# Two chained recurrences solved by sweeps: 32 stretches for the first layer, rounds with gates of the round before for the second

**Trace summary.** One profiled execution on the slowest core, in us unless ns is written; L12 is line 12 of the kernel. 1 busy time (PEld: TensorE's weight loads), 2 busy tenths in 40 slices (PEclk: granted clock), 3 DMA queues, 4 the chain that ended last, 5 costly groups with the idle time before them and its releaser, 6 DMA issues. The chain is left out here.

```text
span 113.9 us, 8918 instructions; the slowest of 8 cores (108.2 to 113.9 us)
## 1 busy us (share of the span) xinstructions
PE 77.4 (68%) x4105; PEld 65.8 (58%) x4105; DVE 68.0 (60%) x331; ACT 54.5 (48%) x284; POOL 0.8 (1%) x6
## 2 busy tenths in 40 slices
PE   5586974577437629999869999589995872765000
PEld 2175973466426618888668778577875762653000
DVE  0033252574347375887888787888788775544900
ACT  5012241464426426768746877477774553333100
POOL 2000000000000000000000000000000000000000
PEclk9999999999999999999999999999999999999965
DMA  3781000000000000000000000000000001011100
GB/s 60 204 244 51 0 6 0 6 9 6 3 6 6 6 0 0 0 0 0 6 0 0 3 0 3 0 0 0 0 0 0 6 17 38 6 52 52 46 12 0
DMA packets 1750, 2.41 MB, mean 21 GB/s; under 512 B 320, under 2 KB 960, under 8 KB 1728
## 3 DMA queue, kind: packets, MB, share of 16 engines
q1 hardware_dynamic: 1728, 2.10, 6.7%
HBM read 1.58 MB, written 0.52 MB: 18 GB/s over the span
## 5 line engine op out<-in xcount | busy, mean ns | idle before, releaser
L175 PE MATMUL acc<-z,w1z_sb 128*32 128x64 f32 x1312 | 27.6, 219 | 8.9 <-issue 8.2
L175 PE MATMUL acc<-h,w1h_sb 128*32 128x64 f32 x1120 | 23.8, 222 | 7.5 <-issue 3.7
L175 PEld LDWEIGHTS acc<-z,w1z_sb 128*32 128x32 f32 x1312 | 22.3, 110 | 9.9 <-issue 9.7
L382 DVE TENSOR_TENSOR gated<-gate,z 128x64 f32<-128x64 f32 x80 | 14.4, 221 | 22.6 <-ACT gate L287 22.6
L175 PE MATMUL acc<-h,wh_sb 128*32 128x64 f32 x1184 | 25.7, 226 | 3.0 <-issue 1.8
L175 PEld LDWEIGHTS acc<-h,w1h_sb 128*32 128x32 f32 x1120 | 18.0, 109 | 12.7 <-ACT h L301 8.5
L287 ACT ACTIVATE gate<-acc 128x64 f32<-128x64 f32 x82 | 13.9, 221 | 23.1 <-PE acc L175 20.1
L301 ACT ACTIVATE h<-mixed 128x64 f32<-128x64 f32 x80 | 16.8, 224 | 14.3 <-DVE mixed L385 14.3
L175 PEld LDWEIGHTS acc<-h,wh_sb 128*32 128x32 f32 x1184 | 20.2, 113 | 4.7 <-issue 3.7
L385 DVE SCALAR_TENSOR_TENSOR mixed<-h,leak,gated 128x64 f32<-128x64 f32 x70 | 16.9, 286 | 0.0
L279 ACT ACTIVATE acc<-xw 128x128 f32<-128x128 f32 x42 | 12.0, 286 | 1.8 <-DVE xw L363 1.8
(11 more groups left out here) (44 smaller groups left out, 35.4 us busy)
## 6 DMA issues: line engine op xcount, KB each, us to landing
x_cols<-x_dram SPq DMA_DIRECT2D x2, 256.0 KB, 5.3
out_dram<-out_cols SPq DMA_DIRECT2D x3, 128.0 KB, 1.8
wx_sb<-wx_dram SPq DMA_DIRECT2D x1, 256.0 KB, 3.2
wh_sb<-wh_dram SPq DMA_DIRECT2D x1, 256.0 KB, 5.7
w1z_sb<-w1z_dram SPq DMA_DIRECT2D x1, 256.0 KB, 6.0
w1h_sb<-w1h_dram SPq DMA_DIRECT2D x1, 256.0 KB, 6.2
out_dram<-out_cols SPq DMA_DIRECT2D x2, 64.0 KB, 1.6
vectors_sb<-vectors_dram SPq DMA_DIRECT2D x1, 4.0 KB, 4.5
```

The lines of the kernel that those rows point to most:

```text
L175: last = nc.tensor.matmul(out[QUAD * j:QUAD * (j + 1)], w[:, c, o * P + QUAD * j:o * P + QUAD * (j + 1)], rows, start=start, stop=False, s ...
L382: nc.vector.tensor_tensor(gated[:, u % 2, c, :], gate[:, c, :], z[:, u % STEPS, c, :], ALU.mult).then_inc(gated_ready, 1)
```

**Starting point.**

- device time, median of 3: 116.39 us
- span of the profiled execution, its slowest core: 113.9 us
- PE / ACT / DVE / POOL busy: 77.4 / 54.5 / 68.0 / 0.8 us
- instructions of PE (matmul) / ACT / DVE / POOL: 4105 / 284 / 331 / 6
- last tanh of the second layer: starts at 105.64 us, 0.42 us for both halves
- flag for the repair loop (line 427): starts at 108.70 us

**Reference program.**

```python
# x: (4, 512, 256); cond_1024: (4, 256)
def layer0(x, h0, Wx, Wh, b):            # h = tanh(x_t @ Wx + b + h @ Wh)
    xw = einsum('ntd,dh->nth', x, Wx) + b
    step = lambda h, xw_t: tanh(xw_t + h @ Wh)
    ...
def layer1(h, z, W, b, alpha):           # Wh, Wz = W[:, :D], W[:, D:]
    gate = sigmoid(h @ Wh.T + z_t @ Wz.T + b)
    h_new = tanh(h * (1.0 - alpha) + gate * z_t)
    ...
x = x + layer0(x, cond_1024, L0_cond_Wx, L0_cond_Wh, L0_cond_b)
x = x + layer1(cond_1024, x, L1_cond_W, L1_cond_b, L1_cond_alpha)
```

**Modification.** The first layer is cut into 32 stretches of 16 steps, a warm-up of 14 steps and 2 sweeps of 16. The second layer stays at 64 chunks of 8 steps and takes 8 rounds. In a round the gates come from the states of the round before (round 1: from `z` and the bias alone), as products of two steps of the chunk (128 columns) in one; the part of `z` is kept in `pre` and put into PSUM again ahead of each round. Within a round the states are carried from step to step by mix and tanh. Rounds 1 to 3 lie under the first layer; `slopes` are made in round 2 alone and used from then on. Products are made of blocks of 64 output rows. GpSimd adds `z` and multiplies gates by `z`. TensorE has no loop. At the end the gates are computed once more and compared with those of round 8, beside the comparison of starts and ends.

```diff
-QUAD = 32
-CHUNKS = 64
-STEPS = TIME // CHUNKS
-LAG = 2
-AHEAD = 3
-SWEEPS = 5
+SPANS, LONG, LEAD = 32, 16, 14
+CHUNKS, STEPS, ROUNDS = 64, 8, 8
+PIECE = 2
+PIECES = STEPS // PIECE
+GROUP = 4
-BURST = 7
+BURST = 8
+TILE = 64
+L0_STEPS = 2 * LONG
+LAG = 6
+SLOPED = 2
...
 # sync: loads in 5 pieces (first: wx, a quarter of x, the vectors; second: wh, a quarter; third: half of x; w1z; w1h)
 # gpsimd
+            for t in range(-STEPS - 1, L0_STEPS):
+                add_z(t, t == L0_STEPS - 1)
+                since = t - (LAG - 1)
+                if since >= 0 and since % PIECE == 0 and since // STEPS < 3:
+                    gate_z(since // STEPS + 1, since % STEPS // PIECE)
+            for n in range(4, ROUNDS + 1):
+                for p in range(PIECES):
+                    gate_z(n, p)
 # tensor
-            def product(out, rows, w, c, o, start=False):
-                for j in range(P // QUAD):
+            def block_of(out_rows, rows, w, c, o, start=False):
+                for i in range(P // TILE):
...
+            def recur0(t):
+                pe.wait_ge(seeded0, t + LEAD)
+                pe.wait_ge(h0_known, h0_done(t - 1))
+                for o in range(NC):
+                    for c in range(NC):
+                        done = block_of(sum0(t)[:, o * SPANS:(o + 1) * SPANS], start0(t % LONG)[:, c, :], wh_sb, c, o)
+                done.then_inc(summed0, 1)
+            for t in range(1 - LEAD, L0_STEPS):
+                recur0(t)
...
+                    done = multiply_x(gates_bank[part], part, 0, GROUP, [o])
...
+                    done = multiply_z(p, [o])
...
+                    done = multiply_h(n, p, [o])
...
+            for n in range(5, ROUNDS + 2):
+                for p in range(PIECES):
+                    pe.wait_ge(seeded1, PIECES * (n - 2) + p + 1)
+                    wait_h1(n, p)
+                    multiply_h(n, p).then_inc(summed1, 1)
...
-            with pe.Fori(0, SWEEPS - 1):
-                sweep()
-            sweep(last=True)
 # scalar
+            def open_gate(n, p, after=False):
+                act.wait_ge(summed1, job(n, p))
+                nc.scalar.activation(piece(gate_after if after else gate, p), bank_piece(p), ACT.Sigmoid).then_inc(gate_ready, 1)
+            def keep(p):
+                nc.scalar.activation(piece(pre, p), bank_piece(p), ACT.Copy).then_inc(kept, 1)
+            def seed1(n, p, bias=False):
+                if n > 0:
+                    act.wait_ge(gate_ready, job(n, p))
+                nc.scalar.activation(bank_piece(p), bias1[:, :, :, :] if bias else piece(pre, p), ACT.Copy).then_inc(seeded1, 1)
...
+            for t in range(1 - LEAD, L0_STEPS):
+                step0(t, t == L0_STEPS - 1)
+                if t == -1:
+                    act.wait_ge(xw_ready, 5)
+                    for p in range(PIECES):
+                        seed1(0, p, bias=True)
...
+                since = t - LAG
+                if 0 <= since < 3 * STEPS:
+                    n, k = since // STEPS + 1, since % STEPS
+                    if n == SLOPED and k > 0:
+                        square(k - 1)
+                    for c in range(NC):
+                        act.wait_ge(mixed_ready, NC + h1_done(n, k, c))
+                        nc.scalar.activation(state1(k)[:, c, :], mixed[c][:, 0:CHUNKS], ACT.Tanh).then_inc(h1_ready, 1)
...
+                since = t - (LAG - 1)
+                if 0 <= since < 3 * STEPS:
+                    n, p = since // STEPS + 1, since % STEPS // PIECE
+                    if since % PIECE == 0:
+                        open_gate(n, p)
+                        if n == 1:
+                            keep(p)
+                    elif n > 1:
+                        seed1(n, p, bias=n == 3)
...
+            for n in range(5, ROUNDS + 1):
+                for k in range(3 if n == 5 else 0, STEPS):
+                    round_step(n, k)
+                    if n > 5 and k == 0:
+                        seed1(n, 2)
+                    if k == (3 if n == 5 else 2):
+                        seed1(n, 3)
+                    if n < ROUNDS and k in (4, 6):
+                        seed1(n + 1, (k - 4) // 2)
+                    if k == 1 and n > 5:
+                        open_gate(n, 3)
+                    if k in (3, 5, 7):
+                        open_gate(n + 1, (k - 3) // 2, after=n == ROUNDS)
+            open_gate(ROUNDS + 1, 3, after=True)
 # vector
+            def mix(n, k):
+                if k % PIECE == 0:
+                    dve.wait_ge(gated_ready, job(n, k // PIECE))
+                for c in range(NC):
+                    if k == 0:
+                        dve.wait_ge(starts_ready, NC * (n - 1) + c + 1)
+                    else:
+                        dve.wait_ge(h1_ready, h1_done(n, k - 1, c))
+                    nc.vector.scalar_tensor_tensor(mixed[c][:, 0:CHUNKS], before1(n, k)[:, c, :], leak[:, c:c + 1], gated[:, k, c, :], ALU.mult, ALU.add)\
+                        .then_inc(mixed_ready, 1)
...
+            def next_starts(n):
...
+            def compare(agree, one, other):
+                nc.vector.scalar_tensor_tensor(agree[0], one, AGREE, other, ALU.subtract, ALU.is_le)
+                return nc.vector.scalar_tensor_tensor(agree[1], one, AGREE, other, ALU.add, ALU.is_ge)
...
+            for n in range(4, ROUNDS + 1):
+                for k in range(STEPS):
+                    mix(n, k)
...
+                if n < ROUNDS:
+                    next_starts(n)
...
+            compare([agree1[:, i] for i in range(2)], start1(ROUNDS)[:, :, 1:CHUNKS], state1(STEPS - 1)[:, :, 0:CHUNKS - 1]).then_inc(checked, 1)
+            for p in range(PIECES):
+                dve.wait_ge(gate_ready, job(ROUNDS + 1, p))
+                compare([flat(agree_gates[:, i], p) for i in range(2)], flat(gate, p), flat(gate_after, p)).then_inc(checked, 1)
+            dve.wait_ge(counted, 1)
+            nc.vector.tensor_reduce(counted_all[:, :], count[0:1, 0:COUNTS], mybir.AxisListType.X, ALU.add).then_inc(checked, 1)
```

More of the change, by code:

```diff
@@ L13, with place, two_recurrences @@
 P = 128
-QUAD = 32
 NC = D // P
-CHUNKS = 64
-STEPS = TIME // CHUNKS
-LAG = 2
-AHEAD = 3
-SWEEPS = 5
+SPANS, LONG, LEAD = 32, 16, 14
+CHUNKS, STEPS, ROUNDS = 64, 8, 8
+HALVES = LONG // STEPS
+PIECE = 2
+PIECES = STEPS // PIECE
+GROUP = 4
 AGREE = 2.0 ** -17
-FIRST = AHEAD + 1
 STORE_ENDS = 2, 4, 6, 7, 8
 BANK = 512
-BURST = 7
+BURST = 8
 DMA_INC = 16
[L27 to L35, removed]
+TILE = 64
+L0_STEPS = 2 * LONG
+LAG = 6
+SLOPED = 2
+VECTORS = 4 * NC
+def place(j):
+    return (j + LEAD) % LONG
+def two_recurrences(nc, first, second, third, w1z, w1h, out):
     fp32 = mybir.dt.float32
@@ L93, in end0 @@
[L93 to L99, removed]
-        def sum0(t):
[L102 to L107, removed]
+        agree0 = sb("agree0", [P, 2, NC, SPANS - 1])
@@ new lines, in two_recurrences @@
+        agree1 = sb("agree1", [P, 2, NC, CHUNKS - 1])
+        agree_gates = sb("agree_gates", [P, 2, STEPS, NC, CHUNKS])
+        agreed = sb("agreed", [P, 2])
+        counted_all = sb("counted_all", [1, 1])
+        again = sb("again", [1, 1], mybir.dt.int32)
+        acc0 = [pb(f"acc0_{i}") for i in range(2)]
+        gates_bank = [pb(f"gates_bank_{p}") for p in range(PIECES)]
+        mixed = [pb(f"mixed_{c}") for c in range(NC)]
+        count = acc0[1]
+        COUNTS = PIECE * NC * CHUNKS
@@ new lines, in start0, with end0, x_of, piece @@
+        def start0(j):
+            return starts0[:, :, 0:SPANS] if j == 0 else h0[:, j - 1, :, :]
+        def end0(j, last=False):
+            if j < LONG - 1:
+                return h0[:, j, :, :]
+            return ends0[:, :, :] if last else starts0[:, :, 1:SPANS + 1]
+        def sum0(t):
+            return acc0[t % 2][:, 0:NC * SPANS]
+        def x_of(j):
+            return x_parts[place(j) // GROUP][:, place(j) % GROUP, :, :]
+        def piece(bank_or_tile, p):
+            return bank_or_tile[:, PIECE * p:PIECE * (p + 1), :, :]
@@ L145, in _ @@
         def _(sp):
[L146 to L155, removed]
+            sp.dma_start(first_sb[:, :], first).then_inc(first_loaded, DMA_INC)
+            sp.dma_start(second_sb[:, :], second).then_inc(second_loaded, DMA_INC)
+            sp.dma_start(third_sb[:, :], third).then_inc(third_loaded, DMA_INC)
             sp.dma_start(w1z_sb[:, :, :], w1z).then_inc(w1z_loaded, DMA_INC)
             sp.dma_start(w1h_sb[:, :, :], w1h).then_inc(w1h_loaded, DMA_INC)
-            store(0)
+            for begin, end in zip((0,) + STORE_ENDS, STORE_ENDS):
+                sp.wait_ge(out_added, end)
+                sp.dma_start(out[:, begin:end], out_cols[:, begin:end]).then_inc(stored, DMA_INC)
             sp.wait_ge(sp_told, 1)
@@ L167, in _, with add_z, gate_z @@
         def _(pool):
+            def add_z(t, last=False):
+                pool.wait_ge(h0_known, h0_done(t))
```

(221 more changed lines are left out.)

472 lines of the change are left out of this document (214 added, 258 removed).

**After the run.** Run time went up by 8.8%.

The kernel became slower: 126.82 us (median of 5, 126.66 to 127.08) against 116.56 us before in the same comparison, a ratio of 1.088 (95% interval 1.081 to 1.095). 113.0 us was predicted. The profiled execution spans 125.0 us against 113.9.

What follows compares the result with a forecast made beforehand. Layer 0's serial steps, then ScalarE's work in layer 1's rounds, were to set the time: start 9.6, steps 18, 2 and 31, rounds 39.5, to 100 us; tail 10.3, span 110.5, plus 2.5: 113.0 us, range 107 to 119.

Steps and rivals of the forecast that it cites:

- the 51 us forecast: Layer 0's 45 steps in series: 18 us for 19 alone, 2 us for early products and seeds, 31 us for 26.
- The direction, 113.0 us and faster: Whole kernel: 113.0 us, range 107 to 119; faster by over 1% 0.68, within 1% 0.12, slower 0.20.
- a way to end slower: Both-layer steps 1.5 us, rounds 8.5 us, from ScalarE's extra work and GpSimd holding up VectorE: 123 us; slower overall 0.20.
- A step of layer 0 alone takes 0.95 us: Layer 0 without layer 1 beside it: product 0.45 to 0.6 us, 0.06 us, tanh 0.21 us, 0.15 us back.
- The clock: TensorE's clock: the forecast had no term for a fall in it.
- A step with both layers takes 1.2 us: Layer 0 beside layer 1: ScalarE's own work 1.05 to 1.35 us, taken as 1.2 us; 26 steps, 31 us.
- The rounds alone, 39.5 us: Five rounds of layer 1 after layer 0 ends, at 7.9 us each with the scans between rounds.
- The tail, 10.3 us: Last tanh to end: 7.8 us before, plus 2.5 us for eight comparisons of 256 columns before the final flag.
- Start and offsets: First recurrent product at 9.6 us, as before; 2.5 us between span and time.
- the first 19 steps: Layer 0's steps alone: 18 us, and 2 us for slow early products and bias seeds.
- the next 26: Layer 0's steps beside layer 1: 31 us in all, at 1.2 us each.
- the 2 us set aside for slow early products and bias seeds: Layer 0's steps alone: 2 us added to the 18 us of 19 steps.

**Why the prediction was wrong.**

The main cause of the slowdown is that layer 0, which in the kernel before ran beside layer 1, now sets the pace for 45 steps in series, and that those steps take 67 us (8.6 to 75.5 us) and not the 51 us forecast. Two things made them long. In the second round of layer 1, the order in which ScalarE's and VectorE's instructions are written puts a square and a slope of layer 1 between two steps of layer 0; with the slope issued one mix later, the kernel took 120.2 us in place of 126.8. And where TensorE had little to do, its clock fell to 1.2 GHz; with matmuls on unused data in its gaps, the kernel took 123.7 us. With both edits it took 116.4 us, a ratio of 1.001 (0.997 to 1.005) to the kernel before: together the two are the whole of the 8.8%.

How much is whose, from the first tanh of layer 0 to its last: 66.0 us in the changed kernel; 59.3 us with the slope moved; 62.3 us with the unused matmuls on a core whose clock fell once more behind round 2, and 60.4 us on one whose clock stayed full; 55.6 us with both. So with the clock full, the order of the instructions costs 4.8 us, and the clock up to 5.6 us. The gain from the moved slope alone holds some of the clock's, since the clock then stayed full through round 2.

Point by point:

- **The direction, 113.0 us and faster: wrong.** It was 126.8 us, outside the range of 107 to 119. The prediction also named a way to end slower: both layers beside each other at 1.5 us a step and rounds at 8.5 us, because gates, reseeds and GpSimd's multiplies hold up ScalarE and VectorE (123 us; these terms add up to 123.8). Its size was right for the first half, 1.64 us a step, though the squares, the slopes and the clock made most of the excess; it was wrong for the rounds.
- **A step of layer 0 alone takes 0.95 us: missed.** It was 1.06 us at full clock, the same for every step without other work. The term that failed is the product: half the columns in half as many pieces was to take 0.45 to 0.6 us, and it took 0.66 us. With all blocks 32 rows wide again it took 0.46 us and a step 0.89 us. So the change paid with its wider blocks what it saved in columns, and the narrow ones would have paid in instructions: waits by issue of up to 1.6 us appeared, and the total was 127.1 us.
- **The clock: put at nothing, without a reason.** The prediction took every duration at full speed. From 16.5 us on, TensorE had the recurrent product alone, 0.66 us in every 1.06 us with idle gaps of under 0.5 us; at 20.8 us the granted clock fell from 2.4 to 1.2 GHz, the product rose to 1.07 us and the step to 1.47 us, and with half a gate product beside it to 1.71 us. With three matmuls on unused data behind each product, the clock stayed full and the steps at 1.06 us, but for two of 1.34 and 1.54 us. The Trainium skill, "TensorE: Matmul & The Clock Gate", section "What's actually happening", says that a gate sets TensorE's clock by how busy the array has been. The trace agrees, also where each gap is short. Step 5's tanh came 20.4 us behind the first with the clock kept up and 23.4 us without.
- **A step with both layers takes 1.2 us: missed, the largest term.** The 26 steps took 42.6 us, 1.64 us each, where 31 us was forecast; the eight from step 15 to 23, beside the round with slopes, took 18.4 us, 2.3 us each. The prediction added up ScalarE's work, 1.05 to 1.35 us, and took the largest sum for the step. But the step is a ring through two queues: tanh of layer 0, square, slope, mix, tanh of layer 1, gate or reseed, tanh of layer 0. At full clock it took 1.8 us, and 2.2 us where the slope ran beside GpSimd's multiply. A second way round passes through the seed and the product, 2.2 us at half clock. With only the seed moved forward, the time was no better (129.0 us), since the first ring stayed. With both causes away, the 26 steps took 35.2 us, 1.35 us each, so some of the miss stays: at the turn behind round 2 one step takes 2.8 us.
- **The rounds alone, 39.5 us: right in the sum, by luck in part.** They took 39.0 us. The settled rounds took 7.3 us, and not the 7.9 us forecast; the first of them, from its first tanh to the next round's, took 9.7 us.
- **The tail, 10.3 us: right in size,** 10.5 us from the last tanh to the end. The flag came 2.9 us later behind that tanh than before, where 2.5 us was forecast for eight comparisons. But the comparisons are done 1.7 us before the last sum on VectorE starts: it waits for TensorE, which counts the compared gates from 116.0 to 119.6 us.
- **Start and offsets.** The first recurrent product began at 8.6 us. The prediction had 9.6 us "as before", where its row has 9.94 us. The time exceeded the span by 1.8 us and not by 2.5 us.

The terms, in spans: 4.4 us more in the first 19 steps, of which keeping the clock up gave back 3.0 us; 11.6 us more in the next 26, of which both edits gave back 7.4 us; 1.4 us less for start, rounds and tail together: 14.6 us, and 0.7 us less between span and time, which gives the 13.8 us of the miss within rounding. In the first 19 steps the longer product adds 2.1 us (0.11 us a step), and the 2 us set aside for slow early products and bias seeds were hardly used (one step of 1.58 us).

What stays open is the other 4.2 us of the 26 steps: the instructions on VectorE at the turn of the round and the waits for GpSimd's multiply (steps of 1.7 us with the slope moved) were seen in the traces, and not taken away.

**What to carry to other kernels.**

Where two recurrences share engines, go round the ring of each step through the queues in the order written, for every round that holds something extra; here the sum of ScalarE's work was 1.35 us at most, and the ring took 1.8 to 2.2 us. An instruction that nothing awaits soon (the slope) belongs behind the next one that is awaited, and moving one link of a ring helps only if no other way round is as long. A chain with little work for TensorE is worth costing at both levels of the clock: in this kernel the step alone took 1.06 us at one and 1.47 us at the other.

**What the runs showed of the hardware.**

- The time of a product went by the width of its blocks as well as by its columns. At full clock, sixteen instructions of 64 output rows over 32 columns took 0.66 us, thirty-two of 32 rows over 64 columns took 0.64 us in the kernel before, and thirty-two of 32 rows over 32 columns took 0.46 us. The last gave steps 0.17 us shorter than the first at full clock, and 0.39 us shorter at half.
- In the kernel with matmuls on unused data in TensorE's gaps, the clock of one core fell for 7 us behind round 2 and that of another, in the same execution, did not: spans of 121.3 and 118.2 us.
- Starting a sum on columns 256 to 511 of a bank, while other columns of it held a seed, spoiled the result: 876 us with the repair loop, against 123.7 us where the same matmuls only added. The Trainium skill, "PSUM — Partial Sum Buffer", section "The four PSUM rules", says that the first matmul of a group clears the written marks over a whole zero region of the bank and that an unmarked element is overwritten. By that rule the seed is lost, and the two runs agree.
- VectorE's slope took 0.28 to 0.32 us, but 0.60 us where GpSimd's multiply of 256 columns (0.72 us) had begun just before it. The Trainium skill, "GPSIMD Engine Reference", section "1. Specifications", has its SBUF interfaces shared with VectorE, with contention where VectorE reads two inputs from SBUF. The trace agrees. In the changed kernel's timeline:

```profile
47.47 0.72 POOL L223 TENSOR_TENSOR gated<-gate,z 128x256 f32<-128x256 f32 x1 [1.41 <-ACT gate L413]
47.74 0.60 DVE L571 SCALAR_TENSOR_TENSOR slopes<-squares,slopes 128x126 f32<-128x126 f32 x1 [0.87 <-ACT squares L409]
...
50.23 0.31 DVE L571 SCALAR_TENSOR_TENSOR slopes<-squares,slopes 128x126 f32<-128x126 f32 x1 [1.24 <-ACT squares L409]
```
